# Order and queues of the first loads in a fused audio tower: the first x tile ahead of the embedding weights, weight evictions by halves, constants through ScalarE's queue

## The diff under test

The order of SyncE's loads becomes: x tile 0, the two halves of the embedding weights, x tile 1, the input projection's weights, then, in step 0 behind the loads of x tiles 2 and 3, six transfers on a new semaphore `c_late`. Eleven small transfers are issued by ScalarE: three (embedding bias, gamma, beta) on `c_row`, eight on `c_const`. The raw buffers lie elsewhere, and `raw_weights_read` is gone. TensorE transposes x tile 0 first, then the weights; each half of the weights is moved out by itself (16 narrower instructions on ScalarE and on VectorE in place of 8). x tile 1 is transposed in the middle of x tile 0's products. The split of the input projection's weights, the exponential of `A_log` and the scaling of `W_out` move into step 0.

```diff
@@ stack of raw buffers: wiraw now over taps/acc, woraw over xs.., wtraw over fade/prod.. @@
-        CONSTS = 17
+        ROWS, CONSTS, LATE = 3, 8, 6
+        WT_BANK = (2, 0, 1, 3, 4, 5, 6, 7)
-        def raw_weights_read(eng):
-            eng.wait_ge(t_wt, PL // 2)
-            eng.wait_ge(a_wi, 2)
-            eng.wait_ge(v_wi, 1)
-            eng.wait_ge(v_wo, NC + 1)
@@ SyncE @@
+            load_x(0, 0)
             for c in range(2):
                 sp.dma_start(wtraw[:, c, :], tok_W[c * DH:(c + 1) * DH, :]).then_inc(c_wt[c], 16)
-            load_x(0, 0)
             load_x(1, 1)
             sp.dma_start(wiraw[:, :, :], W_in.rearrange("(c p) k -> p c k", p=DH)).then_inc(c_wi, 16)
-            (tokb, gamma, beta, dtb, alog, woraw, lnw, lnb, cw, cb, rmsw, Dc, WgT: 17 transfers on c_const)
+            def load_late():
+                (woraw, rmsw, Dc x2, WgT x2: 6 transfers on c_late)
...
                     load_x(2 * g + 2, 0)
                     load_x(2 * g + 3, 1)
+                if isinstance(g, int) and g == 0:
+                    load_late()
@@ GpSimd @@
-            raw_weights_read(pool)
+            pool.wait_ge(c_row, 16 * ROWS)
@@ ScalarE @@
+            (tokb, gamma, beta on c_row; dtb, alog, lnw, lnb, cw x2, cb x2 on c_const: act.dma_start)
+            def turned_weights(c):
+                for r in range(PL // 2):
+                    act.wait_ge(t_wt, c * (PL // 2) + r + 1)
+                    ac.activation(WT[:, 2 * r:2 * r + 2, c * DH:(c + 1) * DH],
+                                  bank[WT_BANK[r]][:, 0:2 * DM].rearrange("p (t d) -> p t d", t=2)
+                                  [:, :, c * DH:(c + 1) * DH], ACT.Copy).then_inc(a_wt, 1)
+            def split_in_weights():
+                act.wait_ge(c_wi, 16)
+                ac.activation(WIh[:, :, :], wiraw[:, :, :], ACT.Copy).then_inc(a_wi, 1)
+                ac.activation(WDT[:, :, :], wiraw[:, :, WI - H:WI], ACT.Copy).then_inc(a_wi, 1)
+                act.wait_ge(c_const, 16 * CONSTS)
+                act.wait_ge(v_alog, 1)
+                ac.activation(expa[:, :], alogc[:, :], ACT.Exp).then_inc(a_expa, 1)
...
                     high(2 * g + 2, 0)
+                if isinstance(g, int) and g == 0:
+                    split_in_weights()
...
             high(0, 0)
+            for c in range(2):
+                turned_weights(c)
             high(1, 1)
-            raw_weights_read(act)
@@ VectorE @@
+            def turned_weights(c):
+                (for each r: WT low part of half c = bank - WT high part of half c, v_wt + 1)
+            def split_in_weights():
+                dve.wait_ge(c_const, 16 * CONSTS)
+                (alogc)
+                dve.wait_ge(a_wi, 1)
+                (WIl = wiraw - WIh)
+                dve.wait_ge(a_expa, 1)
+                (rate)
+            def scale_out_weights():
+                dve.wait_ge(c_late, 16 * LATE)
+                (WO x3)
...
                     low(2 * g + 2, 0)
+                if isinstance(g, int) and g == 0:
+                    split_in_weights()
                 if live(g):
                     norm_a(g, 0)
...
                 if live(g):
                     norm_a(g, 1)
+                if isinstance(g, int) and g == 0:
+                    scale_out_weights()
             low(0, 0)
+            for c in range(2):
+                turned_weights(c)
+            dve.wait_ge(c_row, 16 * ROWS)
-            raw_weights_read(dve)
@@ TensorE @@
+            def turn_weights(c):
                 pe.wait_ge(c_wt[c], 16)
                 for r in range(PL // 2):
+                    if c == 0 and r == 1:
+                        pe.wait_ge(v_xl, 2)
+                    if c == 1:
+                        pe.wait_ge(v_wt, r + 1)
                     (four, now two, transposes into bank[WT_BANK[r]])
+                    last.then_inc(t_wt, 1)
...
             def embed(k, j, taps=(0, PL)):
-                if isinstance(k, int) and k == 0:
-                    pe.wait_ge(v_wt, PL // 2)
...
+                    if isinstance(k, int) and k == 0 and t % 2 == 0:
+                        pe.wait_ge(v_wt, PL // 2 + t // 2 + 1)
...
-                if live(g):
+                if isinstance(g, int) and g == 0:
+                    embed(0, 0, (0, PL // 2))
+                    turn_x(1, 1, 0)
+                    embed(0, 0, (PL // 2, PL))
+                elif live(g):
                     embed(2 * g, 0)
...
             turn_x(0, 0, 0)
-            turn_x(1, 1, 0)
+            for c in range(2):
+                turn_weights(c)
```

More of the change, by code:

```diff
@@ L199, in audio_tower @@
         xTl = sb("xTl", [128, 2, ST * 128], F32R, one)
[L201 to L205, removed]
         emb = sb("emb", [T, 2, DM], stack=one)
@@ L218, in audio_tower @@
         xnl = sb("xnl", [DH, 2, T2], F32R, one)
+        raw = ExitStack()
+        wiraw = sb("wiraw", [DH, 2, WI], stack=raw)
+        raw.close()
         taps = sb("taps", [128, CH, T2], stack=one)
         acc = sb("acc", [128, CH, T2], stack=one)
+        raw = ExitStack()
+        woraw = sb("woraw", [128, NC, DM], stack=raw)
+        raw.close()
         xs = sb("xs", [128, NC, T2], stack=one)
@@ L231, in audio_tower @@
         deceye = sb("deceye", [T, 2 * H, NP], stack=one)
+        raw = ExitStack()
+        wtraw = sb("wtraw", [DH, 2, KP], stack=raw)
+        raw.close()
         fade = sb("fade", [T, 2 * H, NP], stack=one)
@@ L268, in audio_tower @@
         bIn = (bP[0], bP[1], bP[0], bP[1], bY[0], bY[1], bP[0])
+        c_row = sem("c_row")
         c_const = sem("c_const")
+        c_late = sem("c_late")
         c_wt = [sem("c_wt0"), sem("c_wt1")]
@@ L707, in load_x @@
                 sp.dma_start(xraw[:, j, :], at_index(x_t, k)).then_inc(c_x[j], 16)
+            load_x(0, 0)
             for c in range(2):
                 sp.dma_start(wtraw[:, c, :], tok_W[c * DH:(c + 1) * DH, :]).then_inc(c_wt[c], 16)
-            load_x(0, 0)
             load_x(1, 1)
             sp.dma_start(wiraw[:, :, :], W_in.rearrange("(c p) k -> p c k", p=DH)).then_inc(c_wi, 16)
-            for dst, src in ((tokb, tok_b), (gamma, tok_gamma), (beta, tok_beta), (dtb, dt_bias),
-                             (alog, A_log)):
-                sp.dma_start(dst[:, :], src.partition_broadcast(T)).then_inc(c_const, 16)
@@ L717, in _ @@
[L717 to L736, removed]
@@ new lines, in load_late @@
+            def load_late():
+                sp.dma_start(woraw[:, :, :], W_out.rearrange("(c p) d -> p c d", p=128)).then_inc(c_late, 16)
+                with nc.allow_non_contiguous_dma(reason="small constants by partition"):
+                    sp.dma_start(rmsw[:, :], rms_w.rearrange("(c p) -> p c", p=128)).then_inc(c_late, 16)
+                    for half in range(2):
+                        sp.dma_start(Dc[half * HD:(half + 1) * HD, :],
+                                     D.rearrange("(c a) -> a c", a=2)[half, :].partition_broadcast(HD))\
+                          .then_inc(c_late, 16)
+                    for c in range(2):
+                        sp.dma_start(WgT[:, c, :], Wg[:, c * DH:(c + 1) * DH].rearrange("e p -> p e"))\
+                          .then_inc(c_late, 16)
@@ L916, in _ @@
             ac = nc.scalar
[L918 to L922, removed]
+            for dst, src in ((tokb, tok_b), (gamma, tok_gamma), (beta, tok_beta)):
+                act.dma_start(dst[:, :], src.partition_broadcast(T)).then_inc(c_row, 16)
+            for dst, src in ((dtb, dt_bias), (alog, A_log)):
+                act.dma_start(dst[:, :], src.partition_broadcast(T)).then_inc(c_const, 16)
+            with nc.allow_non_contiguous_dma(reason="small constants by partition"):
+                act.dma_start(lnw[:, :], ln_w.rearrange("(c p) -> p c", p=DH)).then_inc(c_const, 16)
+                act.dma_start(lnb[:, :], ln_b.rearrange("(c p) -> p c", p=DH)).then_inc(c_const, 16)
+                act.dma_start(cw[:, 0, :], conv_w[DI:DI + 128, :]).then_inc(c_const, 16)
+                act.dma_start(cw[:, 1:CH, :], conv_w[0:DI, :].rearrange("(c p) k -> p c k", p=128))\
+                   .then_inc(c_const, 16)
+                act.dma_start(cb[:, 0:1], conv_b[DI:DI + 128].rearrange("(p a) -> p a", a=1))\
+                   .then_inc(c_const, 16)
+                act.dma_start(cb[:, 1:CH], conv_b[0:DI].rearrange("(c p) -> p c", p=128)).then_inc(c_const, 16)
+            def turned_weights(c):
[11 more added lines that the diff above has]
+                ac.activation(expa[:, :], alogc[:, :], ACT.Exp).then_inc(a_expa, 1)
             def high(k, j):
@@ L1025, in _ @@
             high(0, 0)
-            act.wait_ge(c_wi, 16)
-            ac.activation(WIh[:, :, :], wiraw[:, :, :], ACT.Copy).then_inc(a_wi, 1)
+            for c in range(2):
+                turned_weights(c)
             high(1, 1)
[L1029 to L1032, removed]
-            raw_weights_read(act)
             bodies(act, body, 3, NG - 1, NG + 1)
@@ L1054, in _ @@
```

(33 more changed lines are left out.)

## The program it belongs to

```python
# patches of 16 samples, stride 8 -> 31 patches; W is 192 x 2048
y = einsum('bnk,dk->bnd', patches, tok_W) + tok_b
h = layernorm(y) * tok_gamma + tok_beta
# state-space block (W_in 192 x 902, W_out 384 x 192)
xn = layernorm(layernorm(h)) * ln_w + ln_b
z, xBC, dt_raw = split(xn @ W_in)
xBC = silu(causal_conv4(xBC, conv_w) + conv_b)
dt = softplus(dt_raw + dt_bias); decay = exp(-dt * exp(A_log))
state = state * decay + dt * x_t B_t ; y = state . C_t + D * x
g = rmsnorm(y * silu(z)) * rms_w
h = h + g @ W_out + layernorm(h)
# one of 3 experts for each sequence, by softmax(mean(layernorm(h)) @ Wg.T)
h = h + weight * (gelu(layernorm(h) @ W1[e] + b1[e]) @ W2[e] + b2[e])
```

## Baseline

| | before |
|---|---|
| time, median of 3 runs | 417.58 us |
| lowest, highest | 417.3, 418.44 us |
| span of the profiled execution, first to last instruction | 415.6 us |
| mean granted TensorE clock, share of full speed | 0.849 |
| TensorE busy (matmul) | 334.2 us, 80% |
| VectorE busy | 260.9 us, 63% |
| GpSimd busy | 192.6 us, 46% |
| ScalarE busy | 173.1 us, 42% |

### Its profile

The page is one execution under the profiler, slowest core; times in us unless marked ns, Lnnn a source line. Parts: engine busy times, 40 slices in busy tenths (PEclk is TensorE's granted clock), DMA queues, the critical chain, the costliest instruction groups (busy, mean ns, idle before and its releaser), DMA issues.

```text
span 415.6 us, 8178 instructions
## 1 busy us (share of the span) xinstructions
PE 334.2 (80%) x2236; PEld 313.9 (76%) x2237; DVE 260.9 (63%) x776; ACT 173.1 (42%) x373; POOL 192.6 (46%) x353
## 2 busy tenths in 40 slices
PE   3829879969979969969979979963308999899991
PEld 3829769959969959959969959953208988888981
DVE  0634678877977977977976877162514655566542
ACT  1611575644653653654553736210004444344430
POOL 2005354554654653663663481131055466666543
PEclk9968998978979979979969955556557999999998
DMA  8633050050050050040020000000011111111100
GB/s 227 150 103 101 3 164 3 6 160 1 25 159 5 24 158 4 21 158 4 20 58 7 20 4 24 0 9 11 18 46 29 30 38 35 34 31 30 26 16 22
DMA packets 16617, 20.62 MB, mean 50 GB/s; under 512 B 7047, under 2 KB 12821, under 8 KB 16397
## 3 DMA queue, kind: packets, MB, share of 16 engines
q1 hardware_dynamic: 12556, 17.15, 13.9%
q0 software_dynamic: 4032, 3.12, 3.2%
HBM read 16.83 MB, written 3.25 MB: 48 GB/s over the span
## 4 chain that ended last, share of the span: by engine, by line
PE 39%; DVE 17%; issue 14%; POOL 12%; DMA 9%; SPq 5%; ACT 2%; POOLq 1%; DVEq 1%; ACTq 0%
PE bank L1403 8%; DMA hid<-hrow 5%; DVE acc L1245 5%; PE bank L613 4%; PE bank L1401 3%; PE bank L1455 3%; PE bank L643 3%; PE bank L1473 3%; PE bank L1494 2%; POOL rows L426 2%; SPq L716 2%; DMA rows<-hid,idg 2%; PE bank L1480 2%; PE bank L1430 2%; POOL rs L833 2%
## 5 line engine op out<-in xcount | busy, mean ns | idle before, releaser
L1403 PE MATMUL bank<-WT,xTh 128*124 128x384 f32 x256 | 87.4, 396 | 0.1
L1401 PE MATMUL bank<-WT,xTl 128*124 128x192 f32 x240 | 65.4, 273 | 0.0
L1245 DVE SCALAR_TENSOR_TENSOR acc<-taps,cw,acc 128x240 f32<-128x240 f32 (+2 forms) x96 | 52.4, 545 | 5.9 <-ACT acc L980 5.9
L1403 PEld LDWEIGHTS bank<-WT,xTh 128*124 128x124 f32 x256 | 53.6, 209 | 0.3 <-issue 0.3
L1401 PEld LDWEIGHTS bank<-WT,xTl 128*124 128x124 f32 x240 | 50.8, 212 | 0.0
L643 PE MATMUL bank<-W2s,hTh 128*124 x108 | 34.2, 365 | 6.9 <-DVE hTl L577 6.7
L1455 PE MATMUL bank<-xnh,WIh 96*128 96x248 f32 x112 | 33.3, 298 | 0.0
L1455 PE MATMUL bank<-xnl,WIh 96*128 96x248 f32 x112 | 33.0, 295 | 0.0
L1455 PE MATMUL bank<-xnh,WIl 96*128 96x248 f32 x112 | 33.0, 295 | 0.0
L426 POOL DMA_INDIRECT rows<-hid,idg x18 | 25.8, 1432 | 12.3 <-issue 12.3
L437 POOL DMA_INDIRECT out<-res,ids x18 | 24.6, 1366 | 13.6 <-issue 13.6
(11 more groups left out here) (194 smaller groups left out, 888.2 us busy)
## 6 DMA issues: line engine op xcount, KB each, us to landing
xraw<-in_x SPq DMA_DIRECT2D x16, 512.0 KB, 5.3
w1raw<-in_L_ffn_W SPq DMA_DIRECT2D x6, 288.0 KB
w2raw<-in_L_ffn_W SPq DMA_DIRECT2D x6, 288.0 KB, 3.5
wtraw<-in_L_tok_W SPq DMA_DIRECT2D x2, 768.0 KB, 7.0
hid<-hrow SPq DMA_DIRECT2D x16, 94.0 KB
wiraw<-in_L_attn_W_in SPq DMA_DIRECT2D x1, 676.5 KB, 11.4
CT<-BC SPq DMA_DIRECT2D x8, 62.0 KB, 4.0
woraw<-in_L_attn_W_out SPq DMA_DIRECT2D x1, 288.0 KB
```

The costliest lines, as they stand in the source:

```text
L1245: st.did(ve.scalar_tensor_tensor(a[:, :, back * SB:T], p[:, :, 0:T - back * SB], cw[:, i, TAPS - 1 - back:TAPS - back], a[:, :, back * SB: ...
L1401: te.matmul(bE[0:T, DM:2 * DM], lo[:, t % ST, w], WT[:, t, 0:DM], start=False, stop=False, skip_group_check=True)
L1403: last = te.matmul(bE[0:T, 0:2 * DM], hi[:, t % ST, w], WT[:, t, :], start=(t == 0), stop=(t == PL - 1), skip_group_check=True)
```

## On the chip

The kernel now needs 1.9% more time.

The change made the kernel slower: 424.82 us (median of 4 runs, 423.85 to 425.99) against 417.44 us for the kernel before on the same chip, a ratio of 1.0186 (95% interval 1.0146 to 1.0226). Forecast were 411.0 us, with a range of 407.5 to 415.5.

The account below looks back on a forecast made before the run. The start was taken as bound by VectorE's wait for 17 constants on one semaphore, until 26.82 us. Splitting it was to save 7.5 us, less about 1 us for ScalarE's issues: 411.0 us, range 407.5 to 415.5.

Parts of the forecast that it names:

- The step that failed: At the start, ScalarE, issuing small loads before its first eviction, comes free between 7 and 14 us; about 1 us taken back.
- The way named for a slower kernel: ScalarE's issues stay stuck past 16 us behind bulk transfers, late constants then hold VectorE; 420 us, chance of slower 0.05.
- Its second half: At the end of the first stage, the late constants hold VectorE again; part of the 420 us case.
- The forecast's own sum: With ScalarE free only at 14 us, the whole start slides by 5 us and only 2 us are gained.
- The order of work: At the start, splitting VectorE's constants wait brings the first normalization to 24.5 to 25.5 us, second tile's read near 29.5.
- The gain of the order: Second tile's result is read near 29.5 us instead of 37.00, behind the first tile's norm chain: 7.5 us off.
- That every later stage shifts equally: Whatever shifts at the pipeline's first full stage shifts every later stage equally; nothing changes in steady stages or second half.

## Review

### Why the prediction was wrong

**The main cause.** The change lets ScalarE issue eleven small loads ahead of its first computation, beside 3236.5 KB of x tiles and weights on SyncE's queue (2 x 512 + 2 x 768 + 676.5). Its program stood in those issues until 22.35 us, 12.19 us of it in a load of 768 bytes, and nothing could be moved out of PSUM before. With the eleven loads issued by SyncE or by GpSimd and nothing else altered, the changed kernel took 0.9875 and 0.9847 of the kernel before (410.9 and 410.1 us) in place of 1.0186 (424.8 us). With the same eleven loads still on ScalarE, but behind its last eviction of weights, it took 0.9894 (411.3 us). So issuing them first on ScalarE cost about 3.1% of the time, some 13 us, and the new order by itself is worth 4 to 6 us. The intervals of these three ratios overlap, so no difference between the three places is shown. The kernel before, with nothing changed but these eleven loads put first on ScalarE, took 1.01 (420.7 us).

**A second harm, hidden under the first.** With only five of the eleven loads left on ScalarE's queue, the broadcasts of one row to 124 rows, and the six smaller ones on SyncE's, ScalarE was free at 5.43 us, and the kernel took 416.5 us, a ratio of 1.0002. Without the long stall, then, 1.3%, near 5.3 us, still lies between it and the 0.9875 with all eleven on SyncE: the embedding weights landed 13.6 and 15.9 us after their issue, where they took 6.3 and 8.9 us with nothing on ScalarE's queue. In the changed kernel itself the weights came as late (12.9 and 15.6 us), but both halves were there by about 18 us and ScalarE copied nothing before 23.64, so there the stall alone set the time. The two harms overlap and do not add up: taking away the stall alone gives back 1.8%, near 7.7 us, and the rest only comes back when the weights land early as well. The forecast did not have the late landing at all. It had the weights later only by the x tile that now goes ahead of them.

**The step that failed.** The forecast said that ScalarE would come free between 7 and 14 us, from a single row in which SyncE took 4.50 us to issue one broadcast. The measured end was 22.35 us. That row showed that an issue can wait beside bulk loads; it was taken as the size of the whole wait, though the two broadcasts behind it took SyncE another 1.49 and 3.08 us in the same timeline. The sum needed was the time until SyncE got all such issues through, which was 13.85 us there (alog: 10.77 + 3.08), and even that was too short for a second queue with 5 broadcasts in front of the element loads.

**The way named for a slower kernel.** It was this mechanism: ScalarE's issues stuck past 16 us. It was priced at 420 us and given 5 in 100, and it came at 424.8. Its second half did not happen: the late constants held nobody, since the scaling of the output weights, which needs them, had no wait at 49.04 us. The price was short because the stall was longer than the one priced. The forecast's own sum had 2 us gained, 415.6 us, with ScalarE free at 14 us; carried on microsecond for microsecond to 22.35 it gives 423.9, and with ScalarE's 1.28 us table load, which moved from the shadow of the weight wait to a place behind the issues, 425.2. That this is so near the measured 424.8 is partly luck: the sum leaves out a copy of 1.7 us on ScalarE (below), and it does not have the 2.3 us that the steady stages gave back.

**The order of work.** The mechanism forecast for it held. The wait of 8.32 us on VectorE for the last constant is gone. With the loads on SyncE the first tile's product was read at 21.23 us (forecast: its end at 20.5 to 21), ScalarE's 16 narrower evictions took 2 x 2.57 us in place of 3.17 and did not lengthen the path beyond that, and the second tile was read at 31.79 us, behind the first tile's norm chain, as said, in place of 37.00. Forecast were 29.5. The missing part is mostly one term: VectorE's 2.03 us subtraction for the input projection was counted, ScalarE's rounding copy ahead of it was not. In the run with GpSimd's issues that copy stands in the path from 23.03 us to the subtraction's start at 24.77, and the first normalization came at 26.80 us where 24.5 to 25.5 had been forecast. In the run with SyncE's issues the load of the third x tile is also queued behind the stalled constants (issued at 18.50 us, used at 22.32), which gives 27.75. A further 1.4 us went between the second tile's read and the first projection, which took 8.7 us here (31.79 to 40.45) and 7.3 before (37.00 to 44.29): VectorE normalized the tile at 38.02 us, but TensorE, still in the next tile's products at a granted clock of 0.68 (35 to 40 us), transposed it only at 39.82. Before, it was transposed 0.5 us after the normalization began (43.12 and 43.65). The gain of the order, forecast at 7.5 us, was thus 3.8 us at the first projection with SyncE's issues and 5.7 with GpSimd's (38.55). In the whole time it was 5.2 us (1.25% of 416.65) and 6.4 us (1.53%).

**That every later stage shifts equally.** This held for the second half and not quite for the steady stages. The changed kernel was 10.9 us late at the first projection and 8.6 us late from 245 us on. Of the 2.3 us between, 1.6 came back in the first full step, at a granted clock of 1.00 and not 0.93 as before. With SyncE's issues the 3.8 us of gain at the first projection had become 6.3 by 239 us; 1.1 us of that fell in the second full step, which took 28.9 us at a granted clock of 0.94 (65.28 to 94.15) and 30.0 at 0.89 before (69.15 to 99.16). TensorE's busy time in that step was 25.6 us and 26.7 before. With GpSimd's issues the gain stayed as it was, 5.7 us at the first projection and 5.9 by 240. So a change at the start can also change the clock that a later step is granted, worth 1.6 and 1.1 us in the two steps named; the forecast had no term for it, and the rest of the 2.3 and 2.5 us was not traced.

**What the pages say to it.** The Trainium skill, page "DMA: Bandwidth & Descriptors", section "Issuing engines are not separate DMA queues", says that transfers run on the same 16 DMA engines whoever starts them, and that starting them on several engines saves only the issuing time, "which is usually small relative to the DMA itself". That loads issued by ScalarE put off loads issued by SyncE fits the first part. The traces differ on the second: 12.19 us for one issue of a 768-byte load is no small time, and here the measurement decides. The same page, section "Why a DMA increments its semaphore by 16 and not by 1", says that a transfer issued by SyncE or ScalarE is spread over the largest number up to 16 that divides its outer size, with the lowest-numbered engines, and that one issued by GpSimd takes all 16, for some copies even where the size does not divide, or else neighbouring engines from a place that moves on with each transfer. An estimate by that rule is that a broadcast to 124 rows from ScalarE uses 4 engines and a weight load of 96 rows all 16, so that each weight load would end with the 4 crowded ones. The late landing with the broadcasts on ScalarE and the early one with them on GpSimd fit this. What does show in the traces is that the DMA engines moved less while as busy: between 2 and 4 us their share was 0.89 both with the five broadcasts on ScalarE and with all eleven loads on SyncE, and they moved 154 GB/s in the first case and 291 in the second. But no view here shows single DMA engines, so the cause is not shown. GpSimd also began issuing only at 2.97 us, behind SyncE's first loads, where ScalarE began at 0.83; these two differences were not separated. That the place in the order matters as well is suggested by the kernel before with the eleven loads on ScalarE: there the weights go first on SyncE, and they landed 6.4 and 11.9 us after issue, against 5.6 and 8.3.

**What stays open.** Why an issue waits at all. It is not the number of transfers alone: six element loads went out without a stall when they were first, and the sixth and seventh stalled behind five broadcasts. It is not ScalarE's queue alone either: with the six small loads behind the bulk loads on SyncE, SyncE stood for 8.74 us in one of 0.5 KB. Whether the rows of the broadcasts or their place beside a given amount of bulk data sets the wait was not tried.

### What to carry to other kernels

Be wary of letting an engine that computes issue loads ahead of its first work while bulk loads are in flight: an issue is an instruction of that engine's program, and one stood for 12 us here. Six small loads alone did not stall (all issued by 4.5 us, ratio 0.9883); with five broadcasts in front of them they did. Such loads can go to an engine that has nothing to do then (SyncE, or an idle GpSimd), or behind the computation; each of the three brought the kernel here 1.1 to 1.5% below the kernel before. When a profile shows one long queueing time in a row of issues, add up the row to its end before moving it to another engine, and look at when the bulk loads land, not only at when the issues end.

### What was not expected of the hardware

- The same load of 768 bytes took ScalarE 12.19 us to issue behind five broadcasts and one more load beside bulk traffic, 0.46 us when only one small load stood in front of it, and 0.56 us behind five broadcasts when the first bulk loads had landed.
- Five broadcasts on ScalarE's queue, 285 KB in all (3 x 93 + 2 x 2.9), put off the landing of 1536 KB of weights on SyncE's queue by some 7 us (from 6.3 and 8.9 to 13.6 and 15.9 us after issue), while the DMA engines were busy: with all eleven loads on ScalarE their share was 0.87 to 1.10 in every 2 us from 2 to 18 us. The same broadcasts from GpSimd, begun 2.1 us later, left it at 6.4 and 9.2 us.
- The six element loads on ScalarE's queue, issued first, put it off by 1.6 and 1.5 us (7.9 and 10.4).
- ScalarE's table load was taken when its program reached the first activation: at 0.83 us with no issues in front, at 4.53, 5.43 and 22.35 us behind them. In the last case it cost 1.28 us of the path.
- The first full step of the pipeline took 24.9 us at a granted clock of 0.93 in the kernel before and 23.3 us at 1.00 in the changed one; the second took 30.0 us at 0.89 in the kernel before and 28.9 us at 0.94 with the changed kernel's small loads on SyncE.
